# The keys-and-values phase of a Perceiver kernel recast from 128-row to paired 64-row matmuls, with the context rounded and split on GpSimd

## What was changed

In the first phase every matmul now has 64 rows. The weights `wk` and `wv` become one tile `wkv`: its upper 64 partitions hold Wk in six chunks of 64 context features, its lower 64 partitions Wv in the same way; each context block is loaded twice, once into each half. A pair is then 18 steps (3 terms x 6 chunks), each one key matmul on the upper rows and one value matmul on the lower rows, into two banks of PSUM of their own; a pair of score matmuls of the previous pair follows steps 5, 9, 13 and 17 (counted from 0). Keys and values have two PSUM banks each instead of four shared ones, and `v_out` one buffer for each half of the heads instead of two. From the second block on, GpSimd rounds the context as well as making its remainder, in six pieces of 128x512, one of each after the key remainder of head pairs 1 to 6; before, ScalarE rounded it in one 128x1536 instruction and GpSimd made the remainder in one. For the first block ScalarE still rounds, in six pieces. In the setup both weights are loaded before the first context block, and the normalised x is laid over the second context buffer, whose load follows the transposes.

```diff
-        wk_raw = sb("wk_raw", [P, CT, INNER])
-        wv_raw = sb("wv_raw", [P, CT, INNER])
+        wkv_raw = sb("wkv_raw", [P, C6, INNER])
         wq = sb("wq", [P, 2, DT, INNER], F32R)
 
-        xn = wv_raw[:].rearrange("p c n -> p (c n)")[:, 0:TT * D].rearrange("p (t d) -> p t d", t=TT)
+        xn = t.ctx_raw[:, 1].rearrange("p c n -> p (c n)")[:, 0:TT * D].rearrange("p (t d) -> p t d", t=TT)
...
-            sp.dma_start(wk_raw[:], dram["L0_xattn_Wk"].rearrange("(c p) n -> p c n", p=P)).then_inc(wk_loaded, 16)
-
-            for b in range(2):
-                sp.dma_start(t.ctx_raw[:, b], t.ctx_blocks[b]).then_inc(t.ctx_loaded[b], 16)
+            for h, n in enumerate(("Wk", "Wv")):
+                sp.dma_start(wkv_raw[heads_of(h)], dram[f"L0_xattn_{n}"].rearrange("(c p) n -> p c n", p=DH)).then_inc(wkv_loaded, 16)
+            t.load_context(sp, 0)
             sp.wait_ge(xT_full, DT)
-            sp.dma_start(wv_raw[:], dram["L0_xattn_Wv"].rearrange("(c p) n -> p c n", p=P)).then_inc(wv_loaded, 16)
+            t.load_context(sp, 1)
...
-            act.wait_ge(wk_loaded, 16)
-            for c in range(CT):
-                act.activation(t.wk[:, 0, c, :], wk_raw[:, c, :], ACT.Copy).then_inc(w_hi, 1)
+            act.wait_ge(wkv_loaded, 32)
+            for c in range(3):
+                act.activation(t.wkv[:, 0, c, :], wkv_raw[:, c, :], ACT.Copy).then_inc(w_hi, 1)
...
-WORK_BANKS = 4
+C6 = C // DH
+SCORES_AFTER = (5, 9, 13, 17)
+PARTS = 6
+PART = C6 // PARTS
...
-        ctxT = sb("ctxT", [P, 2, 2, CT, SB], F32R)
-        k_hi = sb("k_hi1", [P, KEY_SLOTS, SB], F32R)
-        k_lo = sb("k_lo1", [P, KEY_SLOTS, SB], F32R)
+        ctxT = sb("ctxT", [P, 2, 2, C6, SB], F32R)
+        k_hi, k_lo = (sb(f"k_{n}1", [P, KEY_SLOTS, SB], F32R) for n in ("hi", "lo"))
         k_out = sb("k_out", [P, 2, SB])
-        v_out = sb("v_out", [P, 2, G, KT, P])
-        work = ctx.enter_context(nc.psum_tensor("work", [P, WORK_BANKS, 512], F32))
+        v_out = sb("v_out", [P, 2, KT, KT, P])
+        work_k = ctx.enter_context(nc.psum_tensor("work_k", [P, 2, SB], F32))
+        work_v = ctx.enter_context(nc.psum_tensor("work_v", [P, 2, 512], F32))
         sc = ctx.enter_context(nc.psum_tensor("sc1", [P, 2, 2, SB], F32))
         ctx_hi, ctx_lo = sem("ctx_hi"), sem("ctx_lo")
-        k_lo_done = sem("k_lo1_done")
-        work_full, work_free, k_hi_done = sem("work_full"), sem("work_free"), sem("k_hi1_done")
-        sc_full, sc_free = sem("sc1_full"), sem("sc1_free")
...
-                        sp.wait_ge(ctx_lo, j + 1)
-                        sp.dma_start(t.ctx_raw[:, (j + 1) % 2], t.ctx_blocks[j + 1]).then_inc(t.ctx_loaded[(j + 1) % 2], 16)
+                        sp.wait_ge(ctx_lo, (j + 1) * PARTS)
+                        t.load_context(sp, j + 1)
...
-            def context_lo(j):
-                pool.wait_ge(ctx_hi, j + 1)
-                pool.tensor_tensor(ctxT[:, j % 2, 1], t.ctx_raw[:, j % 2], f32(ctxT[:, j % 2, 0]), ALU.subtract)\
+            def context_hi(j, part):
+                c = slice(part * PART, (part + 1) * PART)
+                if part == 0:
+                    pool.wait_ge(t.ctx_loaded[j % 2], 32 * (j // 2 + 1))
+                    if j >= 2:
+                        pool.wait_ge(v_full, (j - 1) * G)
+                pool.tensor_copy(ctxT[:, j % 2, 0, c], t.ctx_raw[:, j % 2, c]).then_inc(ctx_hi, 1)
+
+            def context_lo(j, part):
+                c = slice(part * PART, (part + 1) * PART)
+                pool.wait_ge(ctx_hi, j * PARTS + part + 1)
+                pool.tensor_tensor(ctxT[:, j % 2, 1, c], t.ctx_raw[:, j % 2, c], f32(ctxT[:, j % 2, 0, c]), ALU.subtract)\
                     .then_inc(ctx_lo, 1)
 
-            context_lo(0)
+            for part in range(PARTS):
+                context_lo(0, part)
             for j in range(NSB):
                 for g in range(G):
                     pair = j * G + g
-                    pool.wait_ge(work_free, key_job(j, g) + 1)
+                    pool.wait_ge(k_free, pair + 1)
                     if pair >= KEY_SLOTS:
                         pool.wait_ge(t.k_stored[pair % KEY_SLOTS], 32 * (pair // KEY_SLOTS))
                     pool.tensor_tensor(k_lo[:, pair % KEY_SLOTS, :], k_out[:, pair % 2, :], f32(k_hi[:, pair % KEY_SLOTS, :]),
                                        ALU.subtract).then_inc(k_lo_done, 1)
-                    if g == 3 and j + 1 < NSB:
-                        context_lo(j + 1)
+                    if j + 1 < NSB and 1 <= g <= PARTS:
+                        context_hi(j + 1, g - 1)
+                        context_lo(j + 1, g - 1)
...
-            def context_hi(j):
-                act.wait_ge(t.ctx_loaded[j % 2], 16 * (j // 2 + 1))
-                if j >= 2:
-                    act.wait_ge(work_full, (j - 1) * JOBS)
-                act.activation(ctxT[:, j % 2, 0], t.ctx_raw[:, j % 2], ACT.Copy).then_inc(ctx_hi, 1)
-
-            context_hi(0)
+            act.wait_ge(t.ctx_loaded[0], 32)
+            for part in range(PARTS):
+                c = slice(part * PART, (part + 1) * PART)
+                act.activation(ctxT[:, 0, 0, c], t.ctx_raw[:, 0, c], ACT.Copy).then_inc(ctx_hi, 1)
             for j in range(NSB):
                 for g in range(G):
-                    pair, w = j * G + g, key_job(j, g)
-                    act.wait_ge(work_full, w + 1)
+                    pair = j * G + g
+                    act.wait_ge(k_full, pair + 1)
                     if pair >= KEY_SLOTS:
                         act.wait_ge(sc_full, (pair - KEY_SLOTS + 1) * TT)
                         act.wait_ge(t.k_stored[pair % KEY_SLOTS], 32 * (pair // KEY_SLOTS))
-                    act.activation(k_hi[:, pair % KEY_SLOTS, :], work[:, w % WORK_BANKS, :], ACT.Copy).then_inc(k_hi_done, 1)
+                    act.activation(k_hi[:, pair % KEY_SLOTS, :], work_k[:, pair % 2, :], ACT.Copy).then_inc(k_hi_done, 1)
                     if pair >= 2:
                         act.wait_ge(k_lo_done, pair - 1)
-                    act.activation(k_out[:, pair % 2, :], work[:, w % WORK_BANKS, :], ACT.Copy).then_inc(work_free, 1)
+                    act.activation(k_out[:, pair % 2, :], work_k[:, pair % 2, :], ACT.Copy).then_inc(k_free, 1)
                     half, kt = divmod(g, KT)
-                    w = value_job(j, g)
-                    act.wait_ge(work_full, w + 1)
-                    if j >= 2 and kt == 0:
-                        act.wait_ge(t.v_stored[j % 2][half], 16 * (j // 2))
-                    act.activation(v_out[:, j % 2, half * KT:(half + 1) * KT, kt, :],
-                                   work[:, w % WORK_BANKS, :].rearrange("p (g d) -> p g d", d=P), ACT.Copy).then_inc(work_free, 1)
-                    if g == 2 and j + 1 < NSB:
-                        context_hi(j + 1)
+                    act.wait_ge(v_full, pair + 1)
+                    if j and kt == 0:
+                        act.wait_ge(t.v_stored[half], 16 * j)
+                    act.activation(v_out[:, half, :, kt, :], work_v[:, pair % 2, :].rearrange("p (g d) -> p g d", d=P),
+                                   ACT.Copy).then_inc(v_free, 1)
 
         @block.tensor
         def _(pe):
-            def keys(j, g):
-                w = key_job(j, g)
-                if w >= WORK_BANKS:
-                    pe.wait_ge(work_free, w - WORK_BANKS + 1)
+            upper, lower = heads_of(0), heads_of(1)
+
+            def scores(m):
+                pair, qt = divmod(m, TT)
+                g = pair % G
+                if qt == 0:
+                    pe.wait_ge(k_hi_done, pair + 1)
+                if m >= 2:
+                    pe.wait_ge(sc_free, m - 1)
+                for h in range(2):
+                    r = heads_of(h)
+                    mm = pe.matmul(sc[:, m % 2, h, :], t.q[r, 0, g, qt * P:(qt + 1) * P], k_hi[r, pair % KEY_SLOTS, :], start=True, stop=True)
+                mm.then_inc(sc_full, 1)
+
+            for pair in range(PAIRS):
+                j, g = divmod(pair, G)
+                half, kt = divmod(g, KT)
                 if g == 0:
-                    pe.wait_ge(ctx_lo, j + 1)
+                    pe.wait_ge(ctx_lo, (j + 1) * PARTS)
+                if pair >= 2:
+                    pe.wait_ge(k_free, pair - 1)
+                    pe.wait_ge(v_free, pair - 1)
                 for i, (a, b) in enumerate(TERMS):
-                    for c in range(CT):
-                        mm = pe.matmul(work[:, w % WORK_BANKS, :], t.wk[:, a, c, g * P:(g + 1) * P], ctxT[:, j % 2, b, c, :],
-                                       start=(i == 0 and c == 0), stop=(i == 2 and c == CT - 1))
-                mm.then_inc(work_full, 1)
-
-            def values(j, n):
-                half, kt = divmod(n, KT)
-                w = value_job(j, n)
-                if w >= WORK_BANKS:
-                    pe.wait_ge(work_free, w - WORK_BANKS + 1)
-                for i, (a, b) in enumerate(TERMS):
-                    for c in range(CT):
```

(122 more changed lines are left out.)

## The computation

```python
# x: 512 x 512, context: 8192 x 384, 16 heads of 64
q = layernorm(x) @ Wq          # 512 x 1024
k = context @ Wk               # 8192 x 1024
v = context @ Wv               # 8192 x 1024
sim = q_h @ k_h.T * 64 ** -0.5 # for each head h
out = softmax(sim) @ v_h
x = x + concat(out) @ Wo + bo
...
```

## The kernel as it stood

| | us |
|---|---|
| median of three runs | 2446.5 (2446.1 to 2447.16) |
| the profiled execution: its time | 2447.12 |
| its span | 2445.4 |
| TensorE busy (granted clock, mean of the span: 0.982) | 2339.2 (96%) |
| VectorE busy | 1817.3 (74%) |
| ScalarE busy | 948.2 (39%) |
| GpSimd busy | 316.6 (13%) |
| first key matmul starts, from the span's start | 55.60 |
| VectorE's maxima in the first phase, 512 of them | 603.3 (mean 1221 ns) |
| GpSimd's key remainders, 128 of them | 164.6 (mean 1286 ns) |
| one context load (768 KB), issue to landing, median | 4.9 |
| one key store (256 KB), issue to landing, median | 2.0 |

### One profiled run, no edit

One profiled execution on the slowest core, in us unless ns is written; L12 is line 12 of the kernel. 1 busy time (PEld: TensorE's weight loads), 2 busy tenths in 40 slices (PEclk: granted clock), 3 DMA queues, 4 the chain that ended last, 5 costly groups with the idle time before them and its releaser, 6 DMA issues. The chain is left out here.

```text
span 2445.4 us, 33453 instructions
## 1 busy us (share of the span) xinstructions
PE 2339.2 (96%) x13256; PEld 1531.9 (63%) x13256; DVE 1817.3 (74%) x2353; ACT 948.2 (39%) x1315; POOL 316.6 (13%) x240
## 2 busy tenths in 40 slices
PE   5999999999999899999999999999988999979887
PEld 4666666666666555555555555555556898868676
DVE  4788888888888888787878787878774677562576
ACT  3333333333332454545454545454522234323322
POOL 0232232232222210000000000000012000014100
PEclk9999999999999899999999999999999999989898
DMA  3343443443443543334343343343410000051100
GB/s 129 142 151 144 162 156 137 151 161 145 159 147 141 174 137 119 124 122 122 122 122 122 122 122 122 122 122 122 122 62 26 1 1 1 1 185 61 48 1 18
DMA packets 146428, 265.67 MB, mean 109 GB/s; under 512 B 15968, under 2 KB 28256, under 8 KB 146272
## 3 DMA queue, kind: packets, MB, share of 16 engines
q1 hardware_dynamic: 146272, 263.53, 32.2%
HBM read 153.11 MB, written 110.36 MB: 108 GB/s over the span
## 5 line engine op out<-in xcount | busy, mean ns | idle before, releaser
L533 DVE TENSOR_TENSOR sums<-sums,probs 128x1024 f32<-128x1024 f32 x496 | 609.0, 1229 | 174.6 <-ACT probs L566 174.3
L320 DVE TENSOR_REDUCE maxima<-sc 128x2 f32<-128x1024 f32 x512 | 603.3, 1221 | 159.4 <-PE sc L388 159.4
L566 ACT ACTIVATE probs<-sc 128x1024 f32<-128x1024 f32 x512 | 488.3, 1028 | 452.5 <-PE sc L592 448.8
L604 PE MATMUL po<-probs,v 128*64 128x512 f32 x2048 | 467.5, 599 | 0.0
L589 PE MATMUL sc<-q,k_hi 64*128 64x512 f32 x2048 | 420.0, 407 | 0.7 <-ACT max_rows L559 0.7
L362 PE MATMUL work<-ctxT,wk 128*128 128x512 f32 x1152 | 300.6, 405 | 8.2 <-POOL ctxT L298 8.2
L604 PEld LDWEIGHTS po<-probs,v 128*64 128x64 f32 x2048 | 135.8, 136 | 267.0 <-issue 196.5
L373 PE MATMUL work<-wv,ctxT 128*128 128x512 f32 x1152 | 299.2, 404 | 0.0
L589 PEld LDWEIGHTS sc<-q,k_hi 64*128 64x128 f32 x2048 | 192.4, 185 | 145.0 <-issue 102.2
L362 PEld LDWEIGHTS work<-ctxT,wk 128*128 128x128 f32 x1152 | 207.5, 189 | 94.0 <-issue 46.2
L373 PEld LDWEIGHTS work<-wv,ctxT 128*128 128x128 f32 x1152 | 206.5, 188 | 85.4 <-issue 46.5
(11 more groups left out here) (234 smaller groups left out, 2296.7 us busy)
## 6 DMA issues: line engine op xcount, KB each, us to landing
keys_hi<-k_hi SPq DMA_DIRECT2D x128, 256.0 KB, 2.0
keys_lo<-k_lo SPq DMA_DIRECT2D x128, 256.0 KB, 2.3
values<-v_out SPq DMA_DIRECT2D x32, 1024.0 KB, 4.6
k_hi<-keys_hi SPq DMA_DIRECT2D x128, 256.0 KB, 2.7
k_lo<-keys_lo SPq DMA_DIRECT2D x128, 256.0 KB, 3.0
v<-values SPq DMA_DIRECT2D x128, 256.0 KB, 2.7
ctx_raw<-in_ctx SPq DMA_DIRECT2D x16, 768.0 KB, 4.9
w_raw<-in_L_attn_w SPq DMA_DIRECT2D x8, 1024.0 KB, 14.2
```

Of the source, the lines that this page charges most:

```text
L320: dve.tensor_reduce(t.maxima[:, j, qt, :, g], sc[:, m % 2], AX.X, ALU.max).then_inc(sc_free, 1)
L533: dve.tensor_tensor(s, s, probs[:, i % PS], ALU.add).then_inc(sum_dve, 1)
L566: act.activation(probs[:, i % PS], sc[:, i % SS], ACT.Exp, scale=SCALE).then_inc(p_done, 1)
L604: mm = pe.matmul(po[heads_of(h), :], v[:, pair % VS, kt, heads_of(h)], probs[:, i % PS, h, :], start=(n == 0), stop=(n == PER - 1))
```

## A guess before measuring

The prediction took TensorE to set the first phase's pace, with gaps at row-form changes: 2446.5 less 95 saved, plus 5 and 14 for context-load waits, gives 2370. It forecast 2368 us, range 2335 to 2395.

## Timing with the edit

Run time went down by 2.7%.

The changed kernel takes 2381.9 us (median of 4, 2375.51 to 2385.21) against 2446.83 before: ratio 0.9732, 95% interval 0.972 to 0.9744. The prediction was 2368 with a range of 2335 to 2395.

The account below looks back on a forecast made before the run.

Parts of the forecast that it names:

- The size of the saving: First phase: a head pair falls from 5.87 to 5.12 us, saving 0.75 each and 95 us in all.
- The way to the other side: First phase: key and value passes take turns at 0.216 us, 8.7 a pair, giving 2810 us; slower had chance 0.03.
- its gaps of 0.35 and 0.36 us: First phase, half a pair: two TensorE gaps where the row form changes; the change removes all four of a pair.
- Expectations built on 0.35: Added row-form changes at 0.35 us each: 2600 to 2650 us with scores spread, 2525 to 2565 with two 128-row steps.
- the term that was mis-sized: Block starts: doubled context load, landing in 7 to 10 us, holds GpSimd; 0 to 2 us a block, 14 in all.
- The setup: Before the first key matmul: doubled first-block remainder costs 3.5 us more, the larger weight load may add 1 to 3.
- The rounding on GpSimd: From the second block on: rounding takes GpSimd about 1.0 to 1.4 us, within some 3.6 of 5.12 us.
- the sum of 2370: Whole kernel: 2446.5 - 95 + 5 + 14 = 2370 us, less a little if passes go at 0.216.

## Review

### Why the prediction was right, and where its terms were off

**The main cause of the measured 65 us is the removal of TensorE's stops between 128-row and 64-row matmuls.** Before, each head pair changed the row form four times; a head pair took 5.87 us. With all matmuls in 64-row form it takes 5.04, 106 us less over 128 of them; about 41 of the 106 came back elsewhere. With the loads early enough to keep TensorE from waiting, the kernel took 2349.2 us. With two of the 18 steps of each pair turned back to 128 rows (the two value products of these steps left out), which adds four changes and no step, a pair took 5.86 us again and the kernel 2453.9 us. The Trainium skill states the rule (TensorEngine Tiling (Array Packing), Tiling Modes, Key Properties): changing the tiling mode drains TensorE. It names no price; the runs agree with the rule and give 0.21 to 0.26 us a change. What TensorE does in this time they do not show.

**It is not where the scores are placed, and not a buffer.** The old kernel with its score pairs placed as in the new one, one at a time, has eight changes a pair and took 2554.5 us, 108 more than before. And in the first phase of the old kernel, after its first block had begun, TensorE waited only 2.7 us in all for another engine, so that the new banks of PSUM and the rounding taken off ScalarE had no more than this to give.

**The size of the saving.** The prediction took the pace of two 64-row matmuls side by side from the second phase, 0.233 us, and so a head pair at 5.12 us, which saves 95. Measured: 0.229, 5.04 and 106. The way to the other side, that key and value matmul take turns at 0.216 us each, did not come about. The forecast did not need the price of a change. Read as prices, its gaps of 0.35 and 0.36 us are too high: before, four score pairs and 18 steps at their own paces are 4.82 of 5.87 us, which leaves 0.26 for each of four changes. The idle time in front of a weight load contains time that the matmuls need anyway. Expectations built on 0.35 for the two experiments that add changes were 45 and 71 us too high at their lower bounds.

**What came back: the term that was mis-sized.** The prediction gave 0 to 2 us a block, 14 in all, to the doubled context load that holds GpSimd at head pair 1, and named the mechanism: the load holds it, and its last piece comes just as TensorE enters the next block. It cost 33 us. The load held GpSimd 11.7 us a block (164.0 / 14), where 7 to 10 had been estimated for the landing: from the first of the two requests to the last landing it took 10.7 (median), and 0.9 us passed before the first request, which SyncE issues behind the two stores of the keys. GpSimd then worked without a break at 3.2 us a head pair and ended 1.5 us too late. TensorE lost 20.7 us waiting at 14 block starts, 4 in restarting, 5 at the 1.2 GHz level, to which the granted clock fell after three of these waits, and 2 in six blocks whose pairs took 5.09 us instead of 5.04; the last two were not foreseen, and the cause of the 5.09 stays open. With each load asked for one block earlier, with two lines changed, the kernel took 2349.2 us instead of 2381.9, and all these waits were gone. Its runs lay within 2.0 us; those of the changed kernel within 9.7, with mean granted clocks between 0.975 and 0.980. That the number of falls makes this spread was not shown, as only one of them was profiled.

**Why the load took that long.** A load of 768 KB took 4.9 us before and 9.6 now (medians), where two are asked for at once, one for each half of the partitions; within the phase the first landed after 7.1 us and the second after 10.1. While both ran, the 16 DMA engines were fully busy at 209 to 260 GB/s. The Trainium skill says of transfers to disjoint partition halves that they share the same engines and gain nothing (DMA: Bandwidth & Descriptors, Rules for kernel authors); the trace agrees: twice the bytes took 10.7 us against 4.9, about twice the time. What the halves cost against one load of 128 partitions was not tried.

**The setup.** Forecast 4.5 to 6.5 us, measured 4.9: the doubled remainder of the first block took 7.4 us against 3.4, and the q matmuls ended 1.7 us later, behind the larger weight load.

**The rounding on GpSimd.** It took 0.61 us for a piece. The prediction had 1.0 to 1.4; the 1.4 was the mean of eight such copies in the second phase, which took 0.62 to 4.34 us each. That GpSimd, not ScalarE, waits for the load is worth much more than the rounding: with the rounding back on ScalarE the kernel took 2503.2 us, as the keys were not evicted while ScalarE waited for the load, and TensorE stood 8.4 us in each of 14 blocks. What the rounding's place is worth once the load comes early was not measured.

**The two errors cancelled in part**: the saving was 11 us larger and the return 19 us larger than forecast, which leaves 8; some 4 more lie in the first block (2, at the 1.2 GHz level) and in the passage to the second phase (2.3), for which the sum had no term. So the sum of 2370 was 12 too low and the forecast of 2368 was 14 too low. That it came this close is in part luck.

### What to carry to other kernels

Where matmuls of different row forms alternate, count the changes: here each cost 0.21 to 0.26 us, and two 64-row matmuls side by side cost only 0.013 us more than one 128-row matmul (0.229 against 0.216), at the price of a second load of each context block, into the other half of the partitions. Price such a gap from start to start over a whole period, not by the idle time in front of the next load. And ask for a load as soon as its buffer is free, not in the step that uses it; until that is done, let an engine wait for it on which no other depends soon: the same load cost TensorE 1.5 us a block with GpSimd waiting for it and 8.4 with ScalarE.

### What the runs showed of the hardware

- Two 64-row matmuls on the upper and the lower rows, with different weights and different moving data, go side by side at 0.229 us a pair; one 128-row matmul at 0.216.
- After pauses of TensorE of 1.8, 1.8 and 2.4 us the granted clock went to the 1.2 GHz level for 3 to 4 us, and it went there 1.2 to 1.5 us after work had been resumed; after pauses of 1.7 and 2.3 us it did not.
- GpSimd's rounding copy of 128x512 took 0.60 to 0.63 us here, and 0.62 to 4.34 us (mean 1.41) in the second phase of the kernel before; its subtraction of 128x512 took 1.29 here and a mean of 1.88 there. In that phase VectorE adds with both inputs in SBUF, and here it reduces from PSUM. The runs do not isolate a cause.
